# Score products of attention on the 32 rows of one head, in place of zero-padded queries on all 128

## The chip, the cores and the metric

The kernel runs on the 8 cores of one Trainium2 chip, each core on its own 256 of the 2,048 tokens, with no exchange between cores. The metric is the device time of the slowest core, in microseconds (us), as the median of several runs. Below, TensorE (PE in rows, its weight loads PEld) multiplies matrices, VectorE is DVE, ScalarE is ACT, GpSimd is POOL, and SP is the engine whose queue issues most DMAs. Queues of one engine are served in order.

## What is computed

```
x = x + cross_fp8(layernorm(x), ctx)            # 8-bit block-quantised product with the context
x = x + expert_ffn(layernorm(x), ...)           # 8 low-rank experts, two per token, gelu
x = x + attention(layernorm(x), ctx, ...)       # 16 heads of 32, steps of keys and queries
x = x + ternary_ffn(layernorm(x), ...)          # weights in {-1, 0, 1}, squared relu
```

The third line is the one that matters here:

```
q = fq_sym((x @ Wq + bq) / sqrt(32))     # per token and head: scale = max|.|/127, whole steps
k = fq_sym(ctx @ Wk + bk);  v = fq_sym(ctx @ Wv + bv, per column)
attn = fq_unsigned(softmax(q @ k.T))     # per head, over all 2048 context rows
x = x + (attn @ v) @ Wp + bp
```

## The kernel before

Three blocks of code follow one another on every core; each begins when all engines have ended the one before. `build_front` computes the first two lines of the reference and the keys, values and queries. `build_attention` does scores, softmax and value products. `build_output_and_bitlinear` does the projection and the last line.

**Layout of keys and queries.** Steps are small whole numbers in bf16. `kT` (tile `key_stepsT`) is [128, 4, 2048]: four groups of four heads, and in a group head j lies in partitions 32j to 32j+31. `qz` (tile `query_stepsT`) is [128, 2, 4, 4, 128]: for each token tile t (two of 128 tokens) and group g there are four blocks of 128 columns, one for each head j; block j holds the head's query steps in partitions 32j to 32j+31 and zeros in the other 96. A product over all 128 partitions then gives head j's scores alone.

**How `qz` is filled.** Its memory first holds temporaries of the reference's first line (`CWB`, `XQ`, `XQT`). In the long loop over the 16 feature blocks f of the expert network, GpSimd zeroes the whole tile after its work of f = 2 (L417), and gives the semaphore `qz_s`. At the end of the front TensorE multiplies the queries (L959), VectorE turns them into steps (`head_steps`, L594 to L603, and L765), TensorE transposes them (L830), and the steps are copied from PSUM to their places, 32 partitions a copy: heads 0 and 1 of each tile on ScalarE (L553), heads 2 and 3 on VectorE (L770).

**Attention.** The work is cut into 8 windows w (group w // 2, token tile w % 2), each into 8 units u (head u // 2, half u % 2 of the 2,048 keys). For a unit TensorE makes two score products of 512 columns into one half of the scores' PSUM tile `PS` (L1163). VectorE multiplies them by the key scales and takes the maximum, in one pass of 1,024 columns (L1110). For a head, GpSimd makes the exponent's bias (L1060, L1061), ScalarE the exponentials over 2,048 columns, as 16-bit steps (L1081). TensorE transposes them, 8 blocks of 128 a unit (L1183), ScalarE or VectorE copies them out (L1074 and L1134), and TensorE multiplies them by the values, 8 products of 32 columns a unit (L1193).

TensorE's order is written out by hand: the scores of window 0 and two units of window 1 first; then for each head j of each window the transposes of its two units, and twice (scores of a unit one window and two units ahead, value products of a unit of the head before). A unit's scores wait for VectorE to have read the unit two before (`mx_s`), since `PS` has two halves. Rows of key scales come by DMA, one head at a time, into a ring of five slots, issued by SP when a slot is free. GpSimd also rounds the weights of the last stage between its biases.

Of the kernel before, what the change touches and what calls it, by code (L numbers as in the profile page):

```python
# [27 lines left out]
P = 128  # L28
# [52 lines left out]
def blocks(ap, b):  # L81
    return ap.rearrange("p (a b) -> p a b", b=b)
# [36 lines left out]
def build_front(nc, c, a, s):  # L119
# [11 lines left out]
    with ExitStack() as ctx:  # L131
# [6 lines left out]
        WV = parts.take(KB, KB, P)  # L138
        WQ = WV.rearrange("p g q n -> p g (q n)")
        ZQ = parts.take(KB, TQ)  # L140
        qz = c["qz"][:, :, :, :, :].rearrange("p t g h q -> p (t g h q)")
        parts = Parts(qz)
        CWB, XQ, XQT = parts.take(NB, KB, P), parts.take(QT * D), parts.take(KB, TQ)
        BK = m.sb("f_bk", [P, D])
        BQ = m.sb("f_bq", [P, D])
# [55 lines left out]
        with ExitStack() as early:  # L201
# [47 lines left out]
            "h_ready", "gelu_ready", "mix_ready", "mix_high", "mix_low", "t2_added", "down_done"))  # L249
        t2r_s, ffn_s, z2p_s, zq_s, pq_s, qf_s, qi_s, qtr_s = (S(k) for k in (  # L250
            "t2_masked", "experts_ready", "z2_transposed", "z2T_ready", "q_product", "q_added", "q_steps", "q_transposed"))
        qz_s, v_s, p_s = S("q_zeroed"), S("vector_steps"), S("pool_steps")

        SMALL = ((WRS, WR), (A1S, A1))
        raw = lambda f: RAW[:, f % RF, :]
# [34 lines left out]
        with nc.Block() as block:  # L290
# [77 lines left out]
            def _(pool):  # L368
# [41 lines left out]
                for f in range(FB):  # L410
                    if f + 2 < FB:
                        low_ctx(f + 2)
                        low_w1(f + 2)
                    if f + 1 < FB:
                        low_w2(f + 1)
                    if f == 2:
                        pool.memset(qz.bitcast(F32), 0.0).then_inc(qz_s, 1)  # L417
                for n in range(2 * QT, 3 * QT):
                    power(n)

# [1 line left out]
            def _(act):  # L422
# [122 lines left out]
                for j in range(QT):  # L545
                    act.wait_ge(z2p_s, j + 1)
                    act.copy(ZQ[:, :, j * P:(j + 1) * P], blocks(PH[:, j, :], P)).then_inc(zq_s, 1)
                act.wait_ge(qz_s, 1)
                for t in range(QT):
                    act.wait_ge(qtr_s, t + 1)  # L550
                    for j in range(2):
                        here = slice(HD * j, HD * (j + 1))
                        act.copy(c["qz"][here, t, :, j, :], blocks(KP[here, t, 0:256].bitcast(BF16), P))  # L553

            @block.vector
            def _(dve):
# [198 lines left out]
                        normalise(2 * QT + j - 1)  # L755
                    statistics(2 * QT + j)
                normalise(3 * QT - 1)
                dve.wait_ge(qz_s, 1)
                for t in range(QT):
                    dve.wait_ge(pq_s, t + 1)  # L760
                    if t:
# [1 line left out]
                    head_steps(ACC[:, t, :], BQ, c["sq"][:, t, :], float(HD) ** -0.5, (qf_s, t + 1))  # L763
                    dve.wait_ge(ktr_s, TT - 1 + t)
                    dve.tensor_copy(KI[:, t, :], KR[:, :]).then_inc(qi_s, 1)  # L765
                for t in range(QT):
                    dve.wait_ge(qtr_s, t + 1)
                    for j in range(2, HG):
                        here = slice(HD * j, HD * (j + 1))
                        dve.tensor_copy(c["qz"][here, t, :, j, :], blocks(KP[here, t, 0:256].bitcast(BF16), P))  # L770

            @block.tensor
            def _(pe):
# [192 lines left out]
def build_attention(nc, c, a, s):  # L966
# [9 lines left out]
    STEP = float(2 ** 24)  # L976
    with ExitStack() as ctx:
        m = Memory(nc, ctx)
        K, V, Q, O = c["kT"], c["v"], c["qz"], c["o"]
        SK, sk_in = c["sk"], c["sk_in"]  # L980
        S = m.sb("d_scores", [P, HG, T])
        PI = m.sb("d_steps", [P, HG, T], U16)
# [25 lines left out]
        with nc.Block() as block:  # L1008
# [147 lines left out]
            def _(pe):  # L1156
                def scores(w, u):
                    j, h = u // 2, u % 2
                    if w * U + u >= 2:
                        pe.wait_ge(mx_s, w * U + u - 1)  # L1160
                    for q in range(2):
                        at = h * HALF + q * 512
                        last = pe.matmul(PS[:, h, q * 512:(q + 1) * 512], Q[:, w % QT, w // QT, j, :], K[:, w // QT, at:at + 512],  # L1163
                                         start=True, stop=True)
                    last.then_inc(sc_s, 1)

# [339 lines left out]
def build_program(nc, a, scratch, out):  # L1506
    with ExitStack() as ctx:
        m = Memory(nc, ctx)
        c = {"ones": m.sb("ones", [P, P]), "ident": m.sb("ident", [P, P]), "identb": m.sb("identb", [P, P], BF16),
             "expert": m.sb("expert", [P, P]), "power": m.sb("power", [P, 16]), "first_power": m.sb("first_power", [P, 1]),  # L1510
             "wabs": m.sb("weight_sums", [P, 2, 2 * NB]), "mw": m.sb("weight_means", [P, 5]),
             "sq": m.sb("query_scales", [P, QT, H]), "sv": m.sb("value_scales", [P, KB]),
             "iw": m.sb("weight_inverse", [P, 2]), "si": m.sb("w2_scale", [P, FB]),
             "x": m.sb("x", [P, QT, D]),

             "kT": m.sb("key_stepsT", [P, G, T], BF16), "v": m.sb("value_steps", [P, TT, D], BF16),
             "qz": m.sb("query_stepsT", [P, QT, G, HG, P], BF16)}

        c["ctx"] = m.sb("ctxT", [P, TT, KB, P])
        half = lambda n: c["ctx"][:, n * TT // 2:(n + 1) * TT // 2, :, :].rearrange("p t k n -> p (t k n)").bitcast(BF16)  # L1520
        c["w1i"], c["w2i"] = blocks(half(0), F), blocks(half(1), D)

        c["sk"] = m.sb("key_scales_bcast", [P, RING, T])
        c["sk_in"] = [m.sem("key_scales_in_%d" % j) for j in range(RING)]
        c["gains_in"] = m.sem("gains_in")

        late = lambda n: c["sk"][:, (H + n) % RING, :]
        c["g2"], c["bp"], c["g1"] = late(0)[:, 0:F], late(1)[:, 0:D], late(1)[:, D:2 * D]
        build_front(nc, c, a, scratch)
        c["o"] = m.sb("attention_out", [P, QT, D])  # L1530
        c["wp"] = m.sb("wp_scaled", [P, KB, D])
        build_attention(nc, c, a, scratch)
        build_output_and_bitlinear(nc, c, a, out)
# [54 lines left out]
```

## Time and profile before

| | us |
|---|---|
| median of 3 runs (415.67 to 417.94) | 417.91 |
| the profiled execution, whole | 417.3 |
| its span, slowest core (4) | 415.5 |
| spans of the 8 cores | 401.4 to 415.5 |
| TensorE busy in the span | 349.8 (84%) |
| VectorE busy | 273.8 (66%) |
| ScalarE busy | 208.6 (50%) |
| GpSimd busy | 151.7 (37%) |

Busy time is the time in which an instruction of the engine is recorded; recorded matmuls overlap, so the distance from one start to the next says more of TensorE than durations do. Core 4's front ends at about 269.9 us of the span, attention at about 375.

### The profile page before, as it was taken

Reading aid. Unit: us, or ns where it says so; the run is one execution under the profiler, and the core shown is the slowest. Engines: PE = TensorE matmul, PEld = TensorE weight load, DVE = VectorE, ACT = ScalarE, POOL = GpSimd, SP = SyncE. Lnnn points to the kernel's source line nnn. Section 1 sums busy time; section 2 is a strip of 40 time slices with the busy share of each in tenths; the row PEclk is TensorE's granted clock in tenths of the full one; section 3 lists DMA queues with packets and bytes.
Section 4 is the critical chain, followed back from the end, with each engine's and each line's share of the span. In section 5 each row is a group of like instructions: output and inputs, shape, how many; then the busy total and the mean of one; then the engine's idle time right before and its main releaser. Section 6 shows DMA issues by size and latency. Waiting matters only on the chain. (4 is left out here: it accounts for less than half of the span.)

```text
span 415.5 us, 6136 instructions; the slowest of 8 cores (401.4 to 415.5 us)
## 1 busy us (share of the span) xinstructions
PE 349.8 (84%) x2213; PEld 223.4 (54%) x2213; DVE 273.8 (66%) x537; ACT 208.6 (50%) x323; POOL 151.7 (37%) x221
## 2 busy tenths in 40 slices
PE   0788899799999999996999986589788887877776
PEld 0333476476667666665778743215455664664332
DVE  1889972672433633527577564789789998966872
ACT  1432343563455435322454341228879997991560
POOL 1100841233423222322456211028856765635310
PEclk9988788888888888887999996958989999999979
DMA  6998503304542351201333008294969999200001
GB/s 151 293 269 249 180 0 101 103 4 160 166 130 77 124 164 63 65 0 63 112 120 125 0 13 303 106 313 163 283 256 279 325 235 353 76 3 1 0 1 52
DMA packets 17327, 56.94 MB, mean 137 GB/s; under 512 B 2448, under 2 KB 3216, under 8 KB 14224
## 3 DMA queue, kind: packets, MB, share of 16 engines
q1 hardware_dynamic: 17008, 56.01, 42.5%
q10 hardware_dynamic: 288, 0.52, 0.4%
q8 instruction: 18, 0.29, 0.3%
q14 instruction: 13, 0.11, 0.1%
HBM read 55.88 MB, written 0.66 MB: 136 GB/s over the span
## 5 line engine op out<-in xcount | busy, mean ns | idle before, releaser
L1110 DVE CUSTOM_DVE_ANT_0 d_scores<-d_ps,key_scales_bcast 128x1024 f32<-128x1024 f32 x64 | 75.8, 1218 | 7.7 <-DMA key_scales_bcast<-s_skT 5.5
L1081 ACT ACTIVATE d_steps<-d_scores,d_bias,query_scales 128x2048 uint16<-128x2048 f32 x32 | 67.2, 2099 | 8.4 <-POOL d_bias L1061 8.4
L808 PE MATMUL f_kp<-ctxT,key_scales_bcast 128*128 128x512 f32 x128 | 71.3, 714 | 0.0
L288 POOL TENSOR_TENSOR f_ffn_low<-f_ffn,f_w_high 128x512 fp32r<-128x512 f32 x32 | 43.9, 1371 | 61.3 <-ACT f_w_high L424 61.3
L1163 PE MATMUL d_ps<-key_stepsT,query_stepsT 128*128 128x512 bf16 x128 | 43.1, 425 | 13.5 <-DVE d_max L1110 10.7
L721 DVE TENSOR_TENSOR f_mix<-f_gelu,f_ratio_bcast 128x256 f32<-128x256 f32 x16 | 6.8, 424 | 65.9 <-ACT f_gelu L530 65.9
L808 PEld LDWEIGHTS f_kp<-ctxT,key_scales_bcast 128*128 128x128 f32 x128 | 28.0, 228 | 31.7 <-issue 31.7
L288 POOL TENSOR_TENSOR f_ctx_split<-ctxT,f_ctx_split 128x512 fp32r<-128x512 f32 x16 | 20.8, 1302 | 65.1 <-ACT f_ctx_split L424 65.0
L1183 PE MATMUL d_pp<-identb,d_steps 128*128 128x128 bf16 x512 | 37.6, 227 | 6.8 <-DVE d_stepsT L1134 4.9
L457 ACT ACTIVATE key_scales_bcast<-f_kp,f_bvT 128x512 f32<-128x512 f32 x16 | 11.0, 687 | 56.3 <-PE f_kp L808 56.3
L1183 PEld LDWEIGHTS d_pp<-identb,d_steps 128*128 128x128 bf16 x512 | 31.3, 102 | 9.2 <-DVE d_stepsT L1134 6.2
L777 PE MATMUL f_kp<-f_wk_low_high,f_ctx_split 128*128 128x512 f32 x64 | 31.5, 492 | 0.5 <-DVE f_qk L594 0.5
L1193 PEld LDWEIGHTS d_po<-value_steps,d_stepsT 128*128 128x128 f16 x512 | 20.8, 97 | 14.8 <-DVE d_stepsT L1134 3.7
L778 PE MATMUL f_kp<-f_wk_low_high,f_ctx_split 128*128 128x512 f32 x64 | 27.7, 433 | 0.0
L779 PE MATMUL f_kp<-f_wk_low_high,f_ctx_split 128*128 128x512 f32 x64 | 27.6, 432 | 0.0
L1060 POOL TENSOR_SCALAR d_minus_largest<-d_max,d_minus_sq 128x1 f32<-128x1 f32 x32 | 11.9, 372 | 38.6 <-DVE d_max L1110 37.8
L1074 ACT COPY d_stepsT<-d_pp 128x512 uint32<-128x512 uint32 x37 | 20.8, 583 | 7.9 <-PE d_pp L1183 7.9
L530 ACT ACTIVATE f_gelu<-f_ph,f_bias 128x256 f32<-128x256 f32 x16 | 7.6, 475 | 32.4 <-PE f_ph L849 32.4
L777 PE MATMUL f_ph<-f_zT_split,f_w_high 128*128 128x256 f32 x64 | 21.8, 341 | 1.8 <-POOL f_ffn_low L288 1.8
L849 PE MATMUL f_ph<-f_t,f_ffn 128*128 128x256 f32 x64 | 22.2, 431 | 0.6 <-ACT f_gelu L518 0.6
L1193 PE MATMUL d_po<-value_steps,d_stepsT 128*128 128x32 bf16 x512 | 22.2, 178 | 0.1
L1163 PEld LDWEIGHTS d_ps<-key_stepsT,query_stepsT 128*128 128x128 bf16 x128 | 8.3, 101 | 25.3 <-DVE d_max L1110 22.5
(249 smaller groups left out, 732.7 us busy)
## 6 DMA issues: line engine op xcount, KB each, us to landing
key_scales_bcast<-s_skT SPq DMA_DIRECT2D x16, 1024.0 KB, 11.2
f_ffn<-in_ffn SPq DMA_DIRECT2D x16, 640.0 KB, 5.4
key_scales_bcast<-in_w1T SPq DMA_DIRECT2D x8, 512.0 KB, 6.2
key_scales_bcast<-in_w2T SPq DMA_DIRECT2D x8, 512.0 KB, 7.2
d_w<-in_w1T SPq DMA_DIRECT2D x4, 1024.0 KB, 10.3
d_w<-in_w2T SPq DMA_DIRECT2D x4, 1024.0 KB, 10.0
ctxT<-in_ctxT SPq DMA_DIRECT2D x3, 1024.0 KB, 14.3
ctxT<-in_ctxT SPq DMA_DIRECT2D x4, 256.0 KB, 8.7
```

What stands on the lines that cost most here:

```text
L288: return eng.tensor_tensor(out.bitcast(F32R), x, y, ALU.subtract)
L777: pe.matmul(out, r(left[0]), r(right[0]), start=start, stop=False)
L778: pe.matmul(out, r(left[1]), r(right[0]), start=False, stop=False)
L779: return pe.matmul(out, r(left[0]), r(right[1]), start=False, stop=stop)
L808: last = pe.matmul(kp(("v", i)), WV[:, g, q, :], CTX[:, NB * n:NB * (n + 1), q, :], start=(q == 0), stop=(q == KB - 1))
L849: pe.matmul(PH[:, f % 2, 0:TQ], B1B(f), TA[:, k, :], start=False, stop=True, skip_group_check=(k == 1)).then_inc(h_s, 1)
L1074: act.copy(PT[:, u, :].bitcast(U32), PP[:, u % SLOTS, :].bitcast(U32)).then_inc(eva_s, 1)
L1081: act.activation(PI[:, j, :], S[:, j, :], ACT.Exp, bias=nb[:, w, j:j + 1], scale=c["sq"][:, w % QT, HG * (w // QT) + j:HG * (w // QT) + j ...
L1110: dve.tensor_tensor_reduce(S[:, j, h * HALF:(h + 1) * HALF], PS[:, u % 2, :], SK[:, head % RING, h * HALF:(h + 1) * HALF], 1.0, -3.0e38, A ...
L1163: last = pe.matmul(PS[:, h, q * 512:(q + 1) * 512], Q[:, w % QT, w // QT, j, :], K[:, w // QT, at:at + 512], start=True, stop=True)
L1183: last = pe.transpose(PP[:, u % SLOTS, t * 64:(t + 1) * 64].bitcast(BF16), PI[:, j, at:at + P].bitcast(BF16), c["identb"][:, :])
L1193: last = pe.matmul(PO[:, w % 2, j, :], PT[:, u, t * P:(t + 1) * P].bitcast(F16), V[:, 8 * h + t, HD * at:HD * (at + 1)], start=(h == 0 and ...
```

## The change

The zeroed tile, its zeroing and its semaphore go. The query steps `q` (the tile keeps its name and its memory) are [128, 2, 4, 128], head j of a group in its 32 partitions, so that a token tile is moved out of PSUM by one copy of 128 partitions, on ScalarE. A score product takes the 32 partitions of its head from both operands. The number of score products and their columns are the same; the order of everything is the same.

```diff
-        qz = c["qz"][:, :, :, :, :].rearrange("p t g h q -> p (t g h q)")
-        parts = Parts(qz)
+        parts = Parts(c["q"])
+        QT_ = c["q"][:, 0:QT * D].rearrange("p (t g q) -> p t g q", t=QT, g=G)
...
-                    if f == 2:
-                        pool.memset(qz.bitcast(F32), 0.0).then_inc(qz_s, 1)
...
-                act.wait_ge(qz_s, 1)
                 for t in range(QT):
                     act.wait_ge(qtr_s, t + 1)
-                    for j in range(2):
-                        here = slice(HD * j, HD * (j + 1))
-                        act.copy(c["qz"][here, t, :, j, :], blocks(KP[here, t, 0:256].bitcast(BF16), P))
+                    act.copy(QT_[:, t, :, :], blocks(KP[:, t, 0:256].bitcast(BF16), P))
...
-                dve.wait_ge(qz_s, 1)
...
-                for t in range(QT):
-                    dve.wait_ge(qtr_s, t + 1)
-                    for j in range(2, HG):
-                        here = slice(HD * j, HD * (j + 1))
-                        dve.tensor_copy(c["qz"][here, t, :, j, :], blocks(KP[here, t, 0:256].bitcast(BF16), P))
...
+        Q = c["q"][:, 0:QT * D].rearrange("p (t g q) -> p t g q", t=QT, g=G)
...
+                    rows = slice(HD * j, HD * (j + 1))
                     for q in range(2):
                         at = h * HALF + q * 512
-                        last = pe.matmul(PS[:, h, q * 512:(q + 1) * 512], Q[:, w % QT, w // QT, j, :], K[:, w // QT, at:at + 512],
+                        last = pe.matmul(PS[:, h, q * 512:(q + 1) * 512], Q[rows, w % QT, w // QT, :], K[rows, w // QT, at:at + 512],
                                          start=True, stop=True)
...
-             "qz": m.sb("query_stepsT", [P, QT, G, HG, P], BF16)}
+             "q": m.sb("query_stepsT", [P, QT * G * HG * P], BF16)}
```

## Rows read from the trace of the kernel before

**Rows 1.** The list of cores: span and mean granted clock.
```profile
core 4: 415.5 us, clock 0.874
```
**Rows 2.** Windows of core 4: PE, PEld, DVE, ACT, POOL busy; clock, DMA.
```profile
270.00:276.00 6.00, 4.91 (x10) 0.74 (x10) 4.87 (x9) 1.59 (x1) 0.61 (x2) 0.50 1.01 332
284.00:290.00 6.00, 5.21 (x69) 3.36 (x67) 5.80 (x10) 5.77 (x8) 5.46 (x11) 1.00 0.28 87
300.50:303.50 3.00, 3.00 (x32) 2.37 (x32) 2.40 (x5) 0.78 (x2) 1.52 (x3) 0.50 1.01 295
310.00:340.00 30.00, 25.79 (x386) 18.19 (x382) 30.00 (x57) 29.16 (x36) 20.25 (x43) 1.00 0.89 265
```
**Rows 3.** Groups by line, VectorE: busy us, mean ns, idle before it.
```profile
L1110 DVE CUSTOM_DVE_ANT_0 d_scores<-d_ps,key_scales_bcast 128x1024 f32<-128x1024 f32 x64 | 75.8, 1218 | 7.7 <-DMA key_scales_bcast<-s_skT 5.5 <-PE d_ps L1163 1.0 <-issue 0.8
```
**Rows 4.** Timeline of core 4, attention: start us, us, instruction, idle before.
```profile
284.19 1.22 DVE L1110 CUSTOM_DVE_ANT_0 d_scores<-d_ps,key_scales_bcast 128x1024 f32<-128x1024 f32 x1 [0.83 <-issue]
...
317.66 0.62 PE L1183 MATMUL d_pp<-identb,d_steps 128*128 128x128 bf16 x8 [0.50 <-DVE d_stepsT L1134]
...
318.12 0.59 PE L1163 MATMUL d_ps<-key_stepsT,query_stepsT 128*128 128x512 bf16 x2
...
318.80 0.60 PE L1163 MATMUL d_ps<-key_stepsT,query_stepsT 128*128 128x512 bf16 x2
...
319.24 0.35 PE L1193 MATMUL d_po<-value_steps,d_stepsT 128*128 128x32 bf16 x8
319.32 1.21 DVE L1110 CUSTOM_DVE_ANT_0 d_scores<-d_ps,key_scales_bcast 128x1024 f32<-128x1024 f32 x1
...
319.44 1.05 PE L1183 MATMUL d_pp<-identb,d_steps 128*128 128x128 bf16 x16
...
320.60 0.60 PE L1163 MATMUL d_ps<-key_stepsT,query_stepsT 128*128 128x512 bf16 x2
...
321.61 1.22 DVE L1110 CUSTOM_DVE_ANT_0 d_scores<-d_ps,key_scales_bcast 128x1024 f32<-128x1024 f32 x1
...
330.60 1.21 DVE L1110 CUSTOM_DVE_ANT_0 d_scores<-d_ps,key_scales_bcast 128x1024 f32<-128x1024 f32 x1
```
**Rows 5.** End of the front: timeline; line L466 (ns min/median/max).
```profile
267.88 1.74 DVE L770 COPY query_stepsT<-f_kp 32x512 bf16<-32x512 bf16 x4
268.34 1.16 ACT L553 COPY query_stepsT<-f_kp 32x512 bf16<-32x512 bf16 x2 [2.14 <-PE f_kp L830]
...
L466 ACT COPY key_stepsT<-f_ktr x16: 565/577/586, 78.1 to 244.4; 128x512 bf16<-128x512 bf16 x16
```
**Rows 6.** The zeroing: timeline, line L597 (ns min/median/max), and the window around.
```profile
106.48 1.79 POOL L417 MEMSET query_stepsT<- 128x2048 f32 x1
L597 DVE TENSOR_SCALAR f_key_scales<-f_am x16: 180/181/1855, 65.5 to 241.2; 128x16 f32<-128x16 f32 x16
...
106.00:112.00 6.00, 6.00 (x23) 3.39 (x22) 3.52 (x5) 1.84 (x4) 2.27 (x2) 0.81 0.86 283
```
**Rows 7.** Timeline of TensorE on core 0: 8-row transposes between full products.
```profile
51.04 0.28 PE L778 MATMUL f_ph<-f_zT_split,f_ffn_low 128*128 128x256 f32 x1
51.16 0.28 PE L779 MATMUL f_ph<-f_zT_split,f_w_high 128*128 128x256 f32 x1
51.37 0.29 PE L903 MATMUL f_pt<-ident,f_logitsT 8*128 8x8 f32 x2
51.59 0.38 PE L777 MATMUL f_ktr<-f_zT_split,f_mix_split 128*128 128x256 f32 x1
51.81 0.28 PE L778 MATMUL f_ktr<-f_zT_split,f_mix_split 128*128 128x256 f32 x1
```
**Rows 8.** Timeline of TensorE on core 4 at half clock.
```profile
300.82 1.87 PE L1183 MATMUL d_pp<-identb,d_steps 128*128 128x128 bf16 x16
302.48 1.06 PE L1163 MATMUL d_ps<-key_stepsT,query_stepsT 128*128 128x512 bf16 x2
303.33 0.42 PE L1193 MATMUL d_po<-value_steps,d_stepsT 128*128 128x32 bf16 x8
```

More of the change, by code:

```diff
@@ L251, in build_front @@
             "t2_masked", "experts_ready", "z2_transposed", "z2T_ready", "q_product", "q_added", "q_steps", "q_transposed"))
-        qz_s, v_s, p_s = S("q_zeroed"), S("vector_steps"), S("pool_steps")
+        v_s, p_s = S("vector_steps"), S("pool_steps")
         SMALL = ((WRS, WR), (A1S, A1))
@@ L978, in build_attention @@
         m = Memory(nc, ctx)
-        K, V, Q, O = c["kT"], c["v"], c["qz"], c["o"]
+        K, V, O = c["kT"], c["v"], c["o"]
+        Q = c["q"][:, 0:QT * D].rearrange("p (t g q) -> p t g q", t=QT, g=G)
         SK, sk_in = c["sk"], c["sk_in"]
```

## Prediction, made before the changed kernel was run

> **What bounds the kernel now.** I read first the list of cores: core 4 is the slowest [rows 1], and the page's busy shares of its whole span mix stages with different limits. So I cut that span into windows. While attention runs steadily (310 to 340 us) VectorE is busy 30.00 of 30.00 us, ScalarE 29.16, TensorE 25.79, at full clock [rows 2]. So VectorE sets the pace there, with the 64 multiply-and-maximum passes over the scores, 75.8 us of it [rows 3]. TensorE is behind it with some room, and the question is how much.
>
> The timeline gives it in starts, not in busy time (recorded matmuls overlap) [rows 4]. One unit (half a head's scores for 128 tokens) costs TensorE 0.44 us for the two score products (318.80 to 319.24), 0.20 for eight value products (319.24 to 319.44), and two units share 16 transposes, 318.12 back to 317.66 for eight (0.46), so 0.89 to 0.92 for sixteen. VectorE does a block of eight units in 330.60 - 319.32 = 11.28 us. TensorE needs 8 x 0.44 + 8 x 0.20 + 4 x 0.90 = 8.7 us of it. **The room is 2.6 us in 11.28.** The tightest unit of those rows is the one whose scores start at 320.60 and end 0.60 later: VectorE takes them at 321.61, so they may come 0.41 us late before anybody notices.
>
> **The change, part by part.**
>
> (a) End of the first stage. Eight copies of 32 x 512 steps go, two of 128 x 512 come, both on ScalarE. Now the last query transposes are followed by ScalarE's two copies (1.16 us from 268.34, to 269.50) and VectorE's four (1.74 us from 267.88, to 269.62) [rows 5]. A copy costs by its columns: 128 x 512 takes 0.577 us on ScalarE, 32 x 512 takes 0.58 [rows 5]. After: one copy from 268.34, done at 268.92, and nothing on VectorE. The block that opens attention waits for the last engine, so it opens 269.62 - 268.92 = **0.70 us earlier**. The first token tile's copy lies beside VectorE's second round of head steps and is free both ways. The wait for the zeroing goes too; it had long been met. No DMA is moved; the row loads of key scales and weights hang on score maxima of attention and move with it.
>
> (b) The zeroing on GpSimd: 1.79 us from 106.48. One of VectorE's 16 tiny operations of L597 (128 x 16) takes 1.855 us where the median is 0.181: it is the one that lies beside the zeroing, and stood still with it [rows 6]. So up to 1.79 us on GpSimd and 1.67 on VectorE come free. There TensorE runs without a gap, busy 6.00 of 6.00 us from 106 to 112, and VectorE 3.52 [rows 6]. I cost it at nothing; what hides it is TensorE's own work. Uncovered it would be worth 1.7 us.
>
> (c) The 128 score products: same 512 columns, 32 rows in place of 128. Streaming goes by columns, so I keep 0.44 us a pair. The pair of a unit uses the same 32 rows, and the next unit's waits for VectorE, so nothing can run side by side.
>
> (d) The new thing: TensorE alternates between products of 32 rows and full-height transposes and value products, which it does not do now in this stage. In the steady part every unit enters and leaves such a stretch: 54 units (64 less the 10 ahead of the first transposes), 16 changes a block. The nearest rows are two transposes of 8 rows in the midst of full ones [rows 7] (core 0, at full clock). Normal spacing of starts is 51.16 - 51.04 = 0.12. Into the small ones it is 0.21, so 0.09 more; out of them, the second full product starts 0.22 after the first, so 0.10 more, which is a float weight load that nothing hides (0.38 against 0.28 for the first product says the same). **Bounds for one change: 0 at the low end (if TensorE treats 32 rows as it does 128; a gain has no source, as shown in (c)), 0.09 + 0.10, rounded up to 0.20 us, at the high end.** I take 0.10: the gap plus a bf16 load, since a score pair that starts after idle time, with nothing to hide its load, takes 0.60 us (320.60), and one that starts right behind transposes 0.59 (318.12) [rows 4]; an unhidden bf16 load costs some 0.01.
>
> The Trainium skill's page "TensorEngine Tiling (Array Packing)", Key Properties, speaks against the change: changing the tiling mode, not just the tile, drains the engine. By that rule, the trace agrees, with the 0.09 us gap before the 8-row transposes [rows 7]; the sum by it is the one below, and without it the 416.6 of the third rival.
>
> At 0.10 a block costs TensorE 8.7 + 1.6 = 10.3 of 11.28 us: still under VectorE. The tightest unit: between the copy that releases TensorE at 317.66 and its start at 320.60 lie five changes, +0.50, against idle time of 320.60 - (319.44 + 0.89) = 0.27 us there; it comes 0.2 us late, and has 0.41. **Steady cost: 0.** In the first ten units nothing alternates; at the first join of transposes and scores VectorE already waits 0.83 us (284.19) [rows 4], TensorE runs at 0.50 clock [rows 2], and some two changes at 0.15 land on it: **+0.3 us**.
>
> **Sum.** -0.70 + 0.3 + 0 = -0.4 us on the profiled execution's 417.3 us (span 415.5 and 1.8 outside it), which lies 0.6 under the median of the three runs, 417.91. **Forecast 416.9 us.** About 1% is what a measurement of this kernel can tell from no change; this is well inside.
>
> **Rivals.**
>
> *A change of height costs the upper bound.* At 0.20 us TensorE needs 8.7 + 3.2 = 11.9 us a block and takes the pace from VectorE: +0.6 a block, and since it also stands 0.50 us a block waiting for VectorE's copy (317.66), up to +1.1. With 0.8 x 6.75 blocks = 5.4: 417.3 - 0.7 + 0.3 + 5.4 = 422.3. It decides from (11.28 - 8.7) / 16 = 0.16 us on. Against it: the two 0.10 terms of rows 7 are seen once each, not both at each change. For it: 0.16 is not far from 0.10.
>
> *The clock falls (the slower side).* TensorE's granted clock is 0.50 (1.2 GHz) where attention opens and only score products run, and 1.00 (2.4 GHz) once transposes and value products fill it; it fell to 0.50 again at 300.5 after VectorE's long wait for a load had left TensorE idle [rows 2]. If products on a quarter of the rows keep the clock up less, it falls inside the steady part. At half clock a unit's scores take 0.85, sixteen transposes 1.66 [rows 8], its value products no less than 0.20: 8 x 0.85 + 8 x 0.20 + 4 x 1.66 = 15.0, with 16 changes 16.6 us a block against 11.28, so 0.32 us lost per us spent there. With 32 of the 76 us of steady units (6.75 blocks) at half clock: 32 x 0.32 = +10, so 427. It decides once some 15 us more than now are spent at 0.50. Against: nothing in this trace has a row count that tells, as the zero rows are fed now.
>
> The Trainium skill's page "TensorE: Matmul & The Clock Gate", Part 4, says that transposes do not count as busy for the clock in the same way; by that rule the score products would be the ones that hold it, which makes this rival's 427 likelier. The trace speaks rather against it: with scores alone the clock stood at 0.50, and with transposes joined it was 1.00 [rows 2].
>
> *The change does not do what it says*: TensorE treats 32 rows as it does 128, nothing alternates, and only (a) is left, 416.6.
>
> *Faster*: the zeroing was on the path after all (-1.7) with (a) (-0.7), and VectorE's waits for key scales, 5.5 us in all [rows 3], shrink by one of about 2: 412.9. Against: TensorE has no gap at the zeroing, and these loads hang on maxima that move along.
>
> **Chances.** Forecast 0.47, no mode 0.07, upper bound 0.20, clock 0.19, faster 0.07. Slower by over 1% (over 422): the clock's 0.19 and some two thirds of the upper bound, 0.14: 0.33. Faster by over 1%: 0.06. Within: 0.61. The range leaves out little of the clock case: 413.5 (the lowest of the runs before, 415.67, less the 0.4 of the sum and the 1.7 of the zeroing) to 428. The likeliest case's own range is 415 to 418.5.
>
> **What would show it.** The gap of rows 7 must be there at every score pair: if a value product's start stands 0.54 behind its score pair's, not 0.44, the price is right; 0.64 means the upper bound, 0.44 the third rival. VectorE's idle time in 310 to 340 stays zero by the forecast, 0.8 us a block by the upper bound. The granted clock of the steady windows stays 1.00, or the clock rival holds. The attention stage must open 0.7 us after less work on VectorE's side, with no 32 x 512 copies. It is wrong if score products themselves take other than 0.44 a pair.

## The result and the profile after

| | before | after |
|---|---|---|
| median, us | 417.62 (415.67 to 417.94, 4 runs) | 450.71 (449.37 to 458.81, 4 runs) |
| ratio after / before | | 1.079, 95% interval 1.070 to 1.089 |
| span of the slowest core, profiled | 415.5 | 449.2 |

The change makes the kernel slower by 33.1 us. The forecast was 416.9 us, with a chance of 0.33 for slower, and its range ended at 428, so the number and the range both missed. Ratios and intervals, here and below, come from executions in which no half of the chip lagged behind the other at a lower clock; three kernels below (e2, e3, e9) had too few of them and have no interval.

The page's head: span, busy shares, and the granted clock of TensorE in 40 slices, each slice here 11.2 us.

```profile
span 449.2 us, 6127 instructions; the slowest of 8 cores (435.5 to 449.2 us)
...
PE 398.5 (89%) x2213; PEld 240.5 (54%) x2213; DVE 274.4 (61%) x533; ACT 209.2 (47%) x321; POOL 150.1 (33%) x220
...
PEclk9988788888888888989999885555555555565889
```

From slice 25 to slice 35 the clock stands at 5, that is 0.50 (1.2 GHz); these slices are attention. In the page of before (10.4 us a slice) only slice 27 is that low, in the opening of attention:

```profile
PEclk9988788888888888887999996958989999999979
```

TensorE's busy time has grown by 48.7 us (349.8 before), while VectorE and ScalarE have the same work to within 1 us (273.8 and 208.6 before). The windows of core 2, the slowest after, answer to [rows 2]; columns are the window, its us, then busy us of PE, PEld, DVE, ACT and POOL, the granted clock, and what DMA did.

```profile
284.00:290.00 6.00, 6.00 (x51) 3.71 (x50) 4.34 (x9) 4.51 (x7) 5.44 (x11) 0.50 0.18 56
...
310.00:340.00 30.00, 30.00 (x255) 16.66 (x254) 21.35 (x38) 19.86 (x23) 13.32 (x28) 0.50 0.70 211
```

In the same 30 us VectorE did 57 instructions before and does 38 now. TensorE is busy 30.00 of 30.00 us, against 25.79: the bound has moved from VectorE to TensorE, and it is TensorE at its lower level. Each of the 8 cores has one stretch of 129.7 us at 0.50, and it begins at most 0.4 us after the first score product and ends behind the last (268.0 to 394.7 us on core 2). In 284 to 397 us the clock is above 0.50 only at the very end, on cores 1, 6 and 7, whose attention ends first.

The groups by line on core 2, with busy us, mean ns, and idle time before them, answer to [rows 3]:

```profile
L1100 DVE CUSTOM_DVE_ANT_0 d_scores<-d_ps,key_scales_bcast 128x1024 f32<-128x1024 f32 x64 | 77.3, 1222 | 33.8 <-issue 28.1 <-PE d_ps L1154 5.4
...
L1154 PE MATMUL d_ps<-key_stepsT,query_stepsT 32*128 32x512 bf16 x128 | 65.5, 616 | 2.9 <-DVE d_max L1100 1.5 <-PEq L290 0.9
L1174 PE MATMUL d_pp<-identb,d_steps 128*128 128x128 bf16 x512 | 57.8, 304 | 1.9 <-ACT d_steps L1071 1.9
```

VectorE's pass takes 1,222 ns as before (1,218), but 33.8 us of idle time stand ahead of the 64 passes where there were 7.7. No wait for key scales is left among them: TensorE is later than the loads. Core 4 keeps one, of 1.85 us, and its passes take as long as those of the cores without.

The timeline of core 2 (start, duration, instruction, count, idle time before it) gives the price of a block, as [rows 4] did:

```profile
330.69 1.87 PE L1174 MATMUL d_pp<-identb,d_steps 128*128 128x128 bf16 x16
332.49 1.03 PE L1154 MATMUL d_ps<-key_stepsT,query_stepsT 32*128 32x512 bf16 x2
333.45 0.39 PE L1184 MATMUL d_po<-value_steps,d_stepsT 128*128 128x32 bf16 x8
333.78 1.03 PE L1154 MATMUL d_ps<-key_stepsT,query_stepsT 32*128 32x512 bf16 x2
334.74 0.39 PE L1184 MATMUL d_po<-value_steps,d_stepsT 128*128 128x32 bf16 x8
334.97 1.87 PE L1174 MATMUL d_pp<-identb,d_steps 128*128 128x128 bf16 x16
...
337.94 1.23 DVE L1100 CUSTOM_DVE_ANT_0 d_scores<-d_ps,key_scales_bcast 128x1024 f32<-128x1024 f32 x1 [0.66 <-issue]
355.06 1.23 DVE L1100 CUSTOM_DVE_ANT_0 d_scores<-d_ps,key_scales_bcast 128x1024 f32<-128x1024 f32 x1 [0.66 <-issue]
```

Two units take 334.97 - 330.69 = 4.28 us of TensorE without a gap, so a block of eight takes 17.12 us, and VectorE's starts eight passes apart show the same (355.06 - 337.94). Before it was 11.28.

On core 4, the slowest before, the way from the 11th of VectorE's 64 passes to the last takes 112.4 us, where it took 80.1: **+32.3 us**, nearly all of the result. The first ten units take 13.8 us in place of 13.1.

### The profile page after: what moved, and what is told of

It reads as the page before. It is cut to its first block and busy times, and to the rows that moved or that the text cites. A ratio compares the mean times of both kernels' runs of the same rounds, so it can differ in the third digit from the quotient of the medians.

```text
span 449.2 us, 6127 instructions; the slowest of 8 cores (435.5 to 449.2 us)
## 1 busy us (share of the span) xinstructions
PE 398.5 (89%) x2213; PEld 240.5 (54%) x2213; DVE 274.4 (61%) x533; ACT 209.2 (47%) x321; POOL 150.1 (33%) x220
## 5 line engine op out<-in xcount | busy, mean ns | idle before, releaser
L1100 DVE CUSTOM_DVE_ANT_0 d_scores<-d_ps,key_scales_bcast 128x1024 f32<-128x1024 f32 x64 | 77.3, 1222 | 33.8 <-issue 28.1
L1154 PE MATMUL d_ps<-key_stepsT,query_stepsT 32*128 32x512 bf16 x128 | 65.5, 616 | 2.9 <-DVE d_max L1100 1.5
L1174 PE MATMUL d_pp<-identb,d_steps 128*128 128x128 bf16 x512 | 57.8, 304 | 1.9 <-ACT d_steps L1071 1.9
L1174 PEld LDWEIGHTS d_pp<-identb,d_steps 128*128 128x128 bf16 x512 | 50.2, 141 | 3.9 <-ACT d_steps L1071 2.9
L1184 PEld LDWEIGHTS d_po<-value_steps,d_stepsT 128*128 128x128 f16 x512 | 18.3, 104 | 43.8 <-issue 26.8
L766 PE MATMUL f_kp<-f_wk_low_high,f_ctx_split 128*128 128x512 f32 x64 | 31.0, 484 | 0.5 <-DVE f_qk L589 0.5
L767 PE MATMUL f_kp<-f_wk_low_high,f_ctx_split 128*128 128x512 f32 x64 | 27.2, 425 | 0.0
L768 PE MATMUL f_kp<-f_wk_low_high,f_ctx_split 128*128 128x512 f32 x64 | 27.1, 423 | 0.0
L1184 PE MATMUL d_po<-value_steps,d_stepsT 128*128 128x32 bf16 x512 | 24.0, 189 | 0.1
L528 ACT ACTIVATE f_gelu<-f_ph,f_bias 128x256 f32<-128x256 f32 x16 | 7.6, 475 | 32.4 <-PE f_ph L838 32.4
L422 ACT CAST f_w_high<-f_ffn 128x512 fp32r<-128x512 f32 x32 | 19.7, 616 | 3.8 <-PE f_acc L768 3.8
## 6 DMA issues: line engine op xcount, KB each, us to landing
ctxT<-in_ctxT SPq DMA_DIRECT2D x3, 1024.0 KB, 13.7
```

The costliest lines, as they stand in the source:

```text
L766: pe.matmul(out, r(left[0]), r(right[0]), start=start, stop=False)
L767: pe.matmul(out, r(left[1]), r(right[0]), start=False, stop=False)
L768: return pe.matmul(out, r(left[0]), r(right[1]), start=False, stop=stop)
L1100: dve.tensor_tensor_reduce(S[:, j, h * HALF:(h + 1) * HALF], PS[:, u % 2, :], SK[:, head % RING, h * HALF:(h + 1) * HALF], 1.0, -3.0e38, A ...
L1154: last = pe.matmul(PS[:, h, q * 512:(q + 1) * 512], Q[rows, w % QT, w // QT, :], K[rows, w // QT, at:at + 512], start=True, stop=True)
L1174: last = pe.transpose(PP[:, u % SLOTS, t * 64:(t + 1) * 64].bitcast(BF16), PI[:, j, at:at + P].bitcast(BF16), c["identb"][:, :])
```

## The experiments

The theory after the result: what keeps TensorE at 0.50 is that its score products use 32 of its rows, and the level costs the rest. Rivals: the changes of height between products hold the clock down (or cost time by themselves); the new operand layout or the moved copies do; or it is a state of the whole engine that depends only on how attention opens. The kernels below ran in four groups, each beside runs of the kernel before on the same chip; chips differ by some 10 us (418.8, 408.5, 419.4 and 410.3 us for the kernel before), so each is compared within its group. Line numbers are those of the kernel before. The expectations name times for a chip on which the kernel before takes 418 us; in the groups of 408.5 and 410.3 the difference or the ratio is what is compared.

"Time at 0.50" is the stretch from the first score products until the granted clock rises. It is 13.7 us on seven cores of the kernel before, and 6.8 on one (core 2). It is read from one profiled execution of each kernel. Where a core's raised level is 0.81 and not 1.00, it is counted as raised.

### e1: the score products' rows alone

The tile keeps its zeros and its copies. Only the operands' partitions change.

```diff
+                    rows = slice(HD * j, HD * (j + 1))
-  Q[:, w % QT, w // QT, j, :], K[:, w // QT, at:at + 512]
+  Q[rows, w % QT, w // QT, j, :], K[rows, w // QT, at:at + 512]
```

> The kernel before, with one edit: each score product takes the 32 rows of its head out of the same zero-padded tile; zeroing and the eight copies stay. If the whole loss comes from the score products, it shows it all: attention at clock 0.50 throughout, about 451 us, or 0.7 us above the changed kernel's 450.7. If something in the new layout or the moved copies keeps the clock down, it stays near 418.

Measured: 450.3 us against 418.8, ratio 1.076 (1.069 to 1.083). A window of core 2, columns as above:

```profile
300.00:330.00 30.00, 30.00 (x253) 16.61 (x252) 20.03 (x36) 19.04 (x24) 13.85 (x30) 0.50 0.60 180
```

The same picture as after, with one stretch at 0.50 of 129.7 or 133.1 us on every core. The rows of the score products alone make the loss; what the copies, the layout and the zeroing add is less than the intervals can tell.

### e2 and e12: the changes of height alone

The kernel before, with a product of 32 rows and 32 columns ahead of each score pair; the pair's own first product overwrites its result.

```diff
+                    rows = slice(HD * j, HD * (j + 1))
+                    pe.matmul(PS[:, h, 0:32], c["identb"][rows, :], K[rows, w // QT, 0:32], start=True, stop=True)
```

> The kernel before, score products on all 128 rows, with one tiny extra product ahead of each unit's pair: 32 rows, 32 columns, into columns that the pair then overwrites. It has two changes of height a unit, as the changed kernel has, and 5% more columns at most. Theory rows (the granted clock follows how many rows are fed): clock 1.00 in steady attention, 418 us, up to 423 if a change costs 0.20 us. Theory changes (the gaps at changes of height keep the clock at 0.50): clock 0.50 throughout attention, 450 us or more.

Measured: 423.4 us (417.8 to 426.2) against 418.8, without an interval. It was run again for a verdict:

> The kernel before with a tiny 32-row product ahead of each full-height pair, once more, for an interval. Theory rows with changes of height at 0.10 us: TensorE needs some 10.4 of 11.3 us a block, so ratio 1.000 to 1.004; with changes at 0.20 us: 1.013.

Measured: 410.28 against 410.28, ratio 1.000 (0.997 to 1.003). In both runs the clock rose after 13.7 us on two cores and 17.1 on six, and the steady part ran at the raised level but for 3.4 us at a time. A window and two lines of the timeline of e2, core 4:

```profile
300.00:330.00 30.00, 27.11 (x386) 19.69 (x394) 29.80 (x57) 28.44 (x33) 19.77 (x43) 1.00 0.89 310
```

```profile
322.32 0.18 PE L1162 MATMUL d_ps<-key_stepsT,identb 32*128 32x32 bf16 x1
322.44 0.61 PE L1165 MATMUL d_ps<-key_stepsT,query_stepsT 128*128 128x512 bf16 x2
```

Two changes of height a unit, as many as in the changed kernel, with the clock at 1.00 and VectorE still busy 29.80 of 30.00 us. The small product takes 0.12 us from its start to the next one's, its own columns and the change out of it together. So the changes don't hold the clock down in the steady part, nor cost time where TensorE has room. They are not quite without effect in the opening: the first ten units take 14.4 us on the six cores that rose last, against 13.1 at most before. This is also the test of step (d), and the step stands.

### e3 and e6: one more full-height product ahead of each pair

Its result is overwritten too. In e3 it is added to the changed kernel, in e6 to the kernel before.

```diff
+                    pe.matmul(PS[:, h, 0:512], c["identb"][:, :], K[:, w // QT, 0:512], start=True, stop=True)
```

> The changed kernel with one extra product on all 128 rows, 512 columns, ahead of each unit's pair (its result is overwritten): 50% more score work. Theory rows: the clock rises to 1.00 in steady attention, a block of 8 units needs 8.7 + 1.6 + 8 x 0.22 = 12.1 us of TensorE, and the kernel is faster than the changed one although it works more: 421 to 430 us. Theory changes, or any that says attention is too sparse by time: clock 0.50 stays, 8 x 0.43 us more a block, 475 to 480 us.

Measured: 475.2 us (471.1 to 475.9) against 418.8; no interval. The time is the one that the rival theory had named (475 to 480), and misses the 421 to 430 of the theory rows. It is that of the slowest core, and the cores of the profiled execution fall into two kinds. Two of them, from the list of cores:

```profile
core 0: 421.3 us, clock 0.873
...
core 3: 469.3 us, clock 0.752
```

and a window of each, core 0 first:

```profile
300.00:360.00 60.00, 58.91 (x737) 32.08 (x737) 55.78 (x102) 53.63 (x64) 36.77 (x78) 1.00 0.69 239
...
300.00:400.00 100.00, 100.00 (x744) 49.39 (x741) 58.26 (x103) 55.12 (x64) 36.98 (x79) 0.50 0.42 142
```

Six cores left 0.50 after 27 to 48 us and then kept 1.00 (core 4 0.81); they took 420.6 to 432.1 us, less than the 443.9 to 456.6 of e1's cores on the same chip, **although TensorE has half as many score-sized columns again to do**. Cores 3 and 5 stayed at 0.50 for 157 and 126 us and paid for the extra product at the low level. This execution is the kindest of six: over all of them 15 of 48 cores have a span of 432.2 us or less, and the others 445.4 to 474.2, with 0 to 6 such cores an execution. So the extra product raises the clock on some cores early, and not dependably.

> The kernel before with the same extra full-height product of 512 columns ahead of each unit's pair that the changed kernel got: a block needs 8.7 + 8 x 0.22 = 10.4 us of TensorE, under VectorE's 11.3. Theory rows: clock 1.00 on all cores, 418 to 422 us. It is the control for the extra product: with 32-row pairs behind it six cores rose and two did not, here none may stay at 0.50.

Measured: 410.0 against 408.5, ratio 1.004 (1.001 to 1.006). The clock rose after 3.4 to 6.8 us. Core 0:

```profile
264.00:290.00 26.00, 20.46 (x211) 11.53 (x211) 20.58 (x38) 19.27 (x23) 18.24 (x37) 1.00 0.75 228
```

Here it rose while only score products and the extra ones ran, before the first transposes. That bears on the prediction's reading of [rows 2], taken up below.

### e5 and e8: half of attention on 32 rows, last or first

```diff
+                    rows = slice(0, P) if w < 4 else slice(HD * j, HD * (j + 1))      # e5
+                    rows = slice(0, P) if w >= 4 else slice(HD * j, HD * (j + 1))     # e8
```

and the operands as in e1.

> The kernel before, score products on 128 rows in windows 0 to 3 and on 32 rows in windows 4 to 7. Theory rows, as it holds all the time: the clock is 1.00 until about 325 us and 0.50 from there, 430 to 437 us. Theory entry (32 rows only keep the clock from rising when attention opens at 0.50; once it is 1.00 it stays): clock 1.00 to the end, 417 to 421 us.

Measured: 432.2 us (429.4 to 434.3), ratio 1.037 (1.028 to 1.046). The time alone lies where the first theory put it (430 to 437), but the cores don't do what it says: it wants all of them at 0.50 from 325 us on. In the profiled execution six of them kept their raised level (1.00, on two of them 0.81) through the 32 rows to the last score product. The window and the timeline of core 7, in its second half:

```profile
300.00:330.00 30.00, 27.74 (x392) 17.48 (x388) 30.00 (x57) 28.73 (x37) 20.43 (x43) 1.00 0.88 271
```

```profile
330.11 0.60 PE L1164 MATMUL d_ps<-key_stepsT,query_stepsT 32*128 32x512 bf16 x2 [0.18 <-DVE d_max L1110]
330.64 0.36 PE L1194 MATMUL d_po<-value_steps,d_stepsT 128*128 128x32 bf16 x8
...
331.85 0.62 PE L1184 MATMUL d_pp<-identb,d_steps 128*128 128x128 bf16 x8 [0.39 <-DVE d_stepsT L1134]
332.40 0.60 PE L1164 MATMUL d_ps<-key_stepsT,query_stepsT 32*128 32x512 bf16 x2
```

Core 6 did not keep it. Its windows before and after, and in between VectorE's pass with its wait and TensorE's transposes with theirs:

```profile
302.00:328.00 26.00, 22.50 (x325) 14.75 (x323) 25.23 (x46) 25.54 (x31) 16.91 (x36) 1.00 0.88 291
332.00:376.00 44.00, 44.00 (x371) 24.14 (x370) 30.12 (x53) 28.79 (x34) 20.34 (x43) 0.50 0.47 156
```

```profile
325.28 1.22 DVE L1110 CUSTOM_DVE_ANT_0 d_scores<-d_ps,key_scales_bcast 128x1024 f32<-128x1024 f32 x1 [0.41 <-DMA key_scales_bcast<-s_skT]
...
327.18 0.62 PE L1184 MATMUL d_pp<-identb,d_steps 128*128 128x128 bf16 x8 [0.90 <-DVE d_stepsT L1134]
```

VectorE waited 0.41 us for key scales, TensorE then stood idle for 0.90 us behind VectorE's copy, and at 328.8 us the clock fell and stayed at 0.50 for the 51 us that were left. Core 0 fell in the same way: a wait of 0.75 us on VectorE, 1.23 us of idle time on TensorE. The six cores that kept their level had no wait for key scales in this half, and TensorE never stood idle for more than 0.40 us at once. So 32 rows don't make the clock fall by themselves; it fell where TensorE had stood idle, and then it did not come back.

> The kernel before, score products on 32 rows in windows 0 to 3 and on 128 rows in windows 4 to 7: the mirror of the run in which 32 rows came last, and seven of eight cores kept or regained 1.00 until they had a wait. Theory entry (32 rows keep the clock from rising): clock 0.50 until the full-height scores of window 4 begin, about 64 us after attention opens, then 1.00; 433 to 437 us. If the rise is missed for good once attention has opened slowly: 450 us.

Measured: 422.5 us, ratio 1.035 (1.031 to 1.039). Core 0 while its scores take 32 rows, and once they take 128:

```profile
264.00:319.00 55.00, 54.07 (x408) 28.07 (x409) 40.18 (x71) 35.50 (x42) 30.55 (x62) 0.50 0.73 228
322.00:350.00 28.00, 24.65 (x367) 17.44 (x366) 27.99 (x53) 27.39 (x34) 18.97 (x40) 1.00 0.76 245
```

All cores stood at 0.50 for 61.4 to 64.9 us, and rose 0.7 to 3.8 us after the first full-height score product. The engine had been busy 54.07 of 55.00 us without rising. The loss is 14.0 us, a little less than the 15 to 19 that were expected.

### e4 and e7: in between

64 rows in every unit (e4), and 128 rows in every second unit (e7), on the kernel before with its zeros.

```diff
+                    rows = slice(2 * HD * (j // 2), 2 * HD * (j // 2 + 1))            # e4
+                    rows = slice(0, P) if u % 2 == 0 else slice(HD * j, HD * (j + 1)) # e7
```

> The kernel before, score products on 64 rows (the head's 32 and its neighbour's, whose queries are zeros in this block). It changes height as often as with 32 rows. Theory rows: twice the rows hold the clock better than 32 do; the clock rises on all or most cores some time after attention opens, 418 to 440 us. If anything short of full height counts for nothing: clock 0.50 throughout, about 450 us.

Measured: 416.6 against 408.5, ratio 1.023 (1.018 to 1.027). The clock rose on all cores, after 30.7 to 44.4 us. Core 0 before and after the rise:

```profile
264.00:290.00 26.00, 24.78 (x156) 11.43 (x155) 20.82 (x36) 16.00 (x18) 17.83 (x37) 0.50 0.78 240
292.00:322.00 30.00, 27.18 (x374) 16.24 (x370) 28.32 (x53) 28.79 (x37) 18.88 (x41) 1.00 0.82 244
```

> The kernel before, score products on 128 rows for the even units and on 32 rows for the odd. Theory rows: in between; the clock rises on most cores, later than in the kernel before, 418 to 440 us. Theory changes alone: with half the changes of the changed kernel it would also rise, so it tells only together with the tiny-product run, where all changes were there and the clock rose.

Measured: 410.5 against 408.5, ratio 1.005 (1.002 to 1.008). The clock rose after 20.5 to 27.3 us; cores 5 and 6 lost it once more for 3.4 us, core 3 for 20.5 us behind two waits for key scales of 1.5 us or more, and all got it back. Core 0:

```profile
264.00:278.00 14.00, 12.78 (x57) 4.91 (x57) 11.79 (x21) 8.43 (x10) 9.72 (x19) 0.50 0.55 188
280.00:300.00 20.00, 17.09 (x246) 11.06 (x243) 18.62 (x35) 18.51 (x21) 14.10 (x31) 1.00 0.84 284
```

Put in order, the time at 0.50 after attention opens is:

| scores | time at 0.50, us | kernel |
|---|---|---|
| 128 rows and an extra full product | 3.4 to 6.8 | e6, e9, e11 |
| 128 rows | 6.8 to 13.7 | before |
| 128 rows and a tiny product of 32 | 13.7 to 17.1 | e2, e12 |
| 128 and 32 rows in turn | 20.5 to 27.3 | e7 |
| 64 rows | 30.7 to 44.4 | e4 |
| 32 rows and an extra full product | 27 to 48, two cores 126 and 157 | e3 |
| 32 rows | 129.7 to 133.1, to the end | after, e1 |

In the kernel before, 96 of the 128 rows hold zeros. They add nothing to the result, and yet the clock depends on whether they are fed.

### e9, e11 and e10: can the opening be helped, and do 32 rows then hold?

e9 and e11 are the same kernel: the one before, with the extra full-height product in the first ten units only. e10 adds that the other 54 units take 32 rows.

```diff
+                    first = w * U + u < U + 2
+                    if first:
+                        pe.matmul(PS[:, h, 0:512], c["identb"][:, :], K[:, w // QT, 0:512], start=True, stop=True)
+                    rows = slice(0, P) if first else slice(HD * j, HD * (j + 1))      # e10 alone
```

> The kernel before with the extra full-height product ahead of the pair in the first ten units only (all on 128 rows). With the extra product in all units the clock rose 3.4 to 6.8 us after attention opened, where it takes 13.7 to 17.1 without; here that stays and the later units carry nothing more. Theory rows: VectorE's short waits in the opening block (0.1 us every second unit and 0.8 at the first transposes) go, 1 to 2 us: ratio 0.996 to 0.998. If the opening is not paced by TensorE: ratio 1.000 to 1.002.

Measured: 419.2 against 419.4, no interval. Run again:

> The kernel before with the extra full-height product in the first ten units, once more, since its first measurement has no interval. In its trace the first ten units took 11.6 to 12.8 us in place of 11.8 to 13.1, so by that ratio 0.997 to 0.999 if nothing later gives the gain back; 1.000 if the key-scale loads, which do not come earlier, take it.

Measured: 409.6 against 410.3, ratio 1.000 (0.996 to 1.003). The clock rose after 3.4 to 6.8 us as wanted, and the first ten units took 11.6 to 12.8 us instead of 11.8 to 13.1, yet the kernel's time is the same. Where that gain goes no run separates; the expectation named the loads of key scales, which do not come earlier, and VectorE waits up to 3.91 us for them in e9 and 3.64 in e11. No kernel of this study beats the one before.

> The same opening (ten units on 128 rows with the extra product), then all 54 later units on 32 rows. Theory entry: the clock is up after 3.4 to 6.8 us, stays at 1.00 on 32 rows, and is lost for the rest of attention on a core once VectorE waits for a key-scale load. Cores without such a wait end like those of the kernel before (or 1 us later), cores with one lose up to 0.3 us per us left; the slowest core decides: ratio 1.02 to 1.07. Theory that 32 rows hold nothing: all cores at 0.50 from about 280 us on, ratio 1.07.

Measured: 446.7 against 419.4, ratio 1.069 (1.060 to 1.079). Both theories had allowed that time; the cores decide between them. They fall into two kinds again. From the list of cores:

```profile
core 2: 435.0 us, clock 0.850
...
core 4: 397.9 us, clock 0.961
```

Core 2, its opening, the rest of attention, and the pass that waited:

```profile
264.00:290.00 26.00, 20.00 (x203) 9.96 (x201) 22.01 (x39) 19.75 (x23) 18.55 (x39) 1.00 0.78 240
292.00:380.00 88.00, 88.00 (x743) 49.24 (x742) 62.01 (x110) 56.30 (x65) 39.61 (x84) 0.50 0.52 183
```

```profile
289.04 1.23 DVE L1110 CUSTOM_DVE_ANT_0 d_scores<-d_ps,key_scales_bcast 128x1024 f32<-128x1024 f32 x1 [3.49 <-DMA key_scales_bcast<-s_skT]
```

and core 4, which had no such wait:

```profile
292.00:345.00 53.00, 50.19 (x689) 30.05 (x690) 52.83 (x98) 51.51 (x63) 36.55 (x77) 1.00 0.77 261
```

Cores 1, 4 and 6 never waited for key scales and kept their level to the last score product, 4 and 6 in spans of 397.9 and 397.3 us. Cores 0, 2, 3 and 5 had a first wait for key scales of 0.56 to 3.49 us at 288 to 297 us, TensorE stood idle behind it for 1.04 to 2.92 us, and the clock was at 0.50 for the 85 to 96 us that followed. Core 7 shows that the wait for a load is not the condition. Its clock fell at 287.4 us, before its first such wait, and stayed low for 102 us; what came before was 0.89 us of idle time of TensorE behind VectorE's copy:

```profile
284.74 0.62 PE L1187 MATMUL d_pp<-identb,d_steps 128*128 128x128 bf16 x8 [0.89 <-DVE d_stepsT L1134]
...
290.69 1.23 DVE L1110 CUSTOM_DVE_ANT_0 d_scores<-d_ps,key_scales_bcast 128x1024 f32<-128x1024 f32 x1 [1.73 <-DMA key_scales_bcast<-s_skT]
```

On the three cores that kept their level TensorE never stood idle for more than 0.40 us at once, as in e5. The kernel before has such idle times too: 0.90 to 2.20 us on cores 0, 3 and 6 did not lower its clock at all, and where it fell it was back after 3.4 us [rows 2].

## Why the prediction was wrong, by its steps

**(a) End of the front: right.** Between the last query transposes and the first score product lie 1.36 us in place of 2.03, 0.67 less; 0.70 was forecast. After, one copy is left:

```profile
267.11 0.58 ACT L548 COPY query_stepsT<-f_kp 128x512 bf16<-128x512 bf16 x1 [2.85 <-PE f_kp L819]
268.00 1.86 PE L1154 MATMUL d_ps<-key_stepsT,query_stepsT 32*128 32x512 bf16 x4 [0.92 <-PEq L290]
```

**(b) The zeroing at nothing.** No run took it away alone. Against a gain speaks that on core 2, at a granted clock of 0.86 before and 0.87 after over the first 257 us, the last of the 16 operations of L597 (L592 after) starts at 239.9 us before and at 240.3 after. The times only bound it: e1 keeps the zeroing and the copies and has a ratio of 1.076 (1.069 to 1.083) beside 1.079 (1.070 to 1.089) for the whole change. The intervals overlap; neither 0 nor the 1.7 us of the bound can be told from them.

**(c) A score pair still takes 0.44 us of streaming at 1.00: right.** In e5, core 7, the second product of a pair starts 0.226 us behind the first, with 32 rows as with 128 (medians at 1.00).

**(d) 0.10 us for a change of height: right at full clock.** The prediction asked for 0.54 between the start of a pair and that of its value products if the price was right, and in e5, core 7, it is 330.64 - 330.11 = 0.53. Into the pair, 332.40 - 331.85 = 0.55 behind eight transposes, where [rows 4] has 0.46. The steady cost of it is nothing while the clock is up: in that window VectorE is busy 30.00 of 30.00 us with the scores on 32 rows. The upper-bound rival is out with it. The Trainium skill's page "TensorEngine Tiling (Array Packing)", Key Properties, says that changing the tiling mode drains the engine. The trace agrees, with 0.09 us more in each direction. At 0.50 a change costs 0.10 to 0.14: transposes to scores 1.80 against 1.66 in [rows 8], scores to value products 0.96 against 0.85.

**The step that failed is "Steady cost: 0", which took the clock of the steady windows, 1.00 in [rows 2], over to the changed kernel.** With 2.6 us of room in 11.28 that holds at one level only. The rows of before gave the clock for products on 128 rows only; the forecast and the third rival's 416.6 both rested on carrying it over. The runs showed 0.50 in its place, in every one of those windows and on all 8 cores, and with it 17.12 us of TensorE in a block of 11.28.

**The clock rival had the mechanism, and two of its terms were too small.** The block: 16.6 us worked out, 17.12 measured; the eight value products take 0.23 for 0.20 (8 x 0.03 = 0.24) and the changes 0.10 to 0.14 for 0.10 (some 0.24 over 16). The larger miss is the duration: 32 of 76 us at 0.50, about 2.8 blocks, against all of it. The sum has a slip as well: at its own price of 16.6 - 11.28 = 5.3 us a block, 2.8 blocks make +15 and not +10, so 432 and not 427, which is already outside the range that was meant to hold most of this case. For all of the stage, the 53 units from the 11th pass to the last, it would be 53 / 8 x (17.12 - 11.28) = 38.7 us. The trace has 32.3, mostly because before's 80.1 us hold 5.4 us beyond 53 / 8 x 11.28 = 74.7, the waits for key scales [rows 3], and TensorE's lateness now hides these. The 32 us were a choice without a row behind it. The rows had one value at 0.50 with scores alone, and for products on 32 rows nothing by which the level would come back once lost; half of the stage or all of it were as near. That was a reason to give the rival both ends, 0 and +39 less those waits, and a range up to some 450.

**The weight of the rival.** The argument against it, that nothing in the trace told of a row count, was an absence and not a reason. The reading that spoke for the forecast was that the clock stood at 0.50 with scores alone and was 1.00 with transposes joined. That was a coincidence in time, and the trace of the kernel before already held the counterexample, on a core that the prediction did not read. On core 2 the clock rose at 274.0 us, and the first transpose starts at 279.32; all ten products of the second window are score products:

```profile
270.00:274.00 4.00, 3.10 (x6) 0.40 (x6) 3.90 (x8) 1.49 (x1) 0.61 (x2) 0.50 0.95 268
274.00:279.00 5.00, 2.55 (x10) 0.57 (x10) 4.90 (x11) 1.35 (x3) 2.50 (x5) 1.00 1.03 306
```

In e6 and e9 it rose after 3.4 to 6.8 us, ahead of every transpose on every core. And in the changed kernel every transpose was still there, and the clock never rose. The Trainium skill's page "TensorE: Matmul & The Clock Gate", Part 4, says that transposes do not count as busy for the clock in the same way. The prediction set that aside for its reading of [rows 2]. The runs agree with the page as far as they go: 512 transposes a core did not lift the clock of the changed kernel. A kernel with transposes and no score products was not run.

**The opening.** +0.3 us was forecast for the first ten units, +0.7 measured on core 4 (13.78 for 13.08). There TensorE stays at 0.50 through the join of transposes and scores, where before it reached 1.00 at 283.4 us, 1.6 us into it.

**What adds up.** The span of core 4 went from 415.5 to 447.9 us, +32.4. Its first score product starts 1.93 us earlier (268.01 for 269.94), of which 0.67 are step (a); the other 1.26 lie ahead of the last query transposes and are not explained (on core 2 these start 0.63 us later than before, not earlier). The first ten units take 0.69 more, the passes behind them 32.25, and what follows the last pass 1.42: -1.93 + 0.69 + 32.25 + 1.42 = 32.43. The median's +33.1 is that of another slowest core.

## What to carry to other kernels

Before a product is cut to fewer rows, ask what keeps TensorE's clock up and how much room the stage has at 1.2 GHz: here TensorE had 8.7 us of work in a block of 11.28 us of VectorE at the raised level and about 15 at the lower one, so the level alone decided 32 us. Zero rows that look like waste can be what holds the level, and removing them saved no TensorE time here: two products of 512 columns took 0.44 us either way. When a mechanism is seen in the rows but its duration is not, price it from none of the stage to all of it, and check on every core whether a reading rests on two things that merely began together.

## What the runs showed of the hardware

- TensorE stayed at 0.50 for 129.7 us on all 8 cores when its score products had 32 rows, although it was busy 113.00 of 113.00 us from 284 us on (cores 0 to 5). With 64 rows it rose after 30.7 to 44.4 us, with 128 after 6.8 to 13.7.
- Raising and holding differ. Score products on 32 rows held the raised level to the last score product on six cores of e5 and three of e10; with nothing added they raised it on no core of the changed kernel, of e1 or of e8's first half. On the seven other cores it was lost once TensorE had stood idle for 0.89 to 2.92 us, and stayed at 0.50 for 20 to 102 us, beyond the last score product, where the kernel before was back at 1.00 in 3.4 us or did not fall.
- Cores running the same program part on that: in e10 spans of 397.3 and 443.3 us in one execution, and the slowest core is the metric.
- A change between 32-row and full-height products costs 0.09 to 0.10 us at 1.00 and 0.10 to 0.14 at 0.50, in each direction.

Open: why products of partial height raise the clock less. The runs show that they do, and not by what. That idle time of TensorE sets off the fall on 32 rows is read from what came before each of seven falls; no run changed the idle time alone. Also open is why cores of e3 rose early or late in one and the same program.
